# Fewer semaphore waits in TensorE's queue and two PSUM banks instead of three for the FFN's first product

## The chip, the cores and the metric

The kernel runs on the 8 cores of one Trainium2 chip. Each core does the whole layer for 2 of the 16 sequences, with its own copy of all weights, and no core talks to another. The metric is device time in microseconds (us) of the slowest core. PE is TensorE, DVE is VectorE, ACT is ScalarE, POOL is GpSimd, SP is SyncE.

## What is computed

One transformer layer over x of 16 x 2048 x 1024, in float32 at the inputs and outputs:

```python
# attention, 16 heads of 64, causal
q, k, v = split(x @ w_qkv.T)
p = softplus(q @ k.T * 64**-0.5) ** 2 * causal
attn = p / (sum(p, -1) + 1e-9)
x = layernorm(x + (attn @ v) @ w_proj.T + b_proj)
# feed-forward, 1024 -> 4096 -> 1024, weights rounded to 8 bits per tensor, LoRA of rank 16
h = gelu(x @ Wq_fc.T + b_fc + 2 * (x @ A_fc.T) @ B_fc.T)
h = h @ Wq_proj.T + b_proj + 2 * (h @ A_proj.T) @ B_proj.T
x = layernorm(x + h)
```

## The kernel before

Every engine has its own list of instructions, written by hand through one helper, `kb.op(engine, fn, waits, inc)`. For each pair in `waits` it emits one semaphore wait ahead of the instruction (line 82 of the profile's kernel), in the order of the list, so a matmul with four pairs has four wait instructions before it in PE's queue. A pair whose value is zero emits nothing. PE, DVE, ACT and POOL each count their finished work on a semaphore of their own (sPE, sDV, sAC, sPL).

**Attention, per sequence.** K and V of all 2048 rows are made first (L404, L425), and Q of the first 512 rows (L463, eight feature blocks `qf` in four PSUM banks). Then come four query blocks `j` of 512 rows. A query block is a row of jobs, one for each head and each pair of 128-row key chunks: 16 heads x 2(j+1) jobs, so 320 jobs per sequence. A job is two matmuls of scores (L532, into half `pp` of psA), exp on ACT (L542), ln(1+x) on ACT (L547), the square on DVE (L550), two masks on DVE for the last jobs of a head (L561), and two matmuls against V (L578). PE's list has V of job i-2, then scores of job i. Scores wait for exp of job i-2 (the bank), for Q (`q_ready_t`) and for K and V (`kv_ready`). After a block's jobs the output projection (L657, L662) runs in four row chunks `tc` of two halves `oh`, each followed by a layer norm and a store.

**Weights.** The two FFN matrices are read twice: once for their largest value (L732), once to be rounded (L797 to L814), both on DVE.

**FFN, 16 row tiles of 256.** `tile_prologue` loads the tile (SP), transposes it on PE in four groups of four (L877, all into psT), copies each group out on DVE (L882), and makes the LoRA input u (L894, L903). Then for f = 0 to 31: `emit_fc(f)` is 8 matmuls of 256 columns and one of 16 rows (L927, L935) into a PSUM bank; `emit_gelu(f)` is one activation on ACT (L944); `emit_proj_u2(f)` is 4 matmuls of 512 columns into the four banks of psA and one into psU (L974, L982). PE's list reads fc(f), proj(f-1), fc(f+1), proj(f), and so on. fc goes to psO, psBC, psT in turn; fc(f) waits for the gelu three before it (`psF_free`), for u (`u_ready`), for the rounded weights of its quarter (`qfc_gate`), and, where it writes psT, for the copy of the transposes. proj(f) waits for gelu(f). At f = 1 the list of DVE, ACT and POOL gets the layer norm of the tile before, and proj(0) first waits (L962) until DVE has read psA.

Of the kernel before, what the change touches and what calls it, by code (L numbers as in the profile page):

```python
# [21 lines left out]
CC = C // 128  # L22
# [85 lines left out]
def build_program():  # L108
# [27 lines left out]
    with es:  # L136
# [5 lines left out]
        sDV = Sem(es, nc, "sDV")  # L142
        sAC = Sem(es, nc, "sAC")
# [23 lines left out]
        psO = es.enter_context(nc.psum_tensor("psO", [128, 512], F32))  # L167
# [48 lines left out]
        with esA:  # L216
# [173 lines left out]
            for s in range(SEQ):  # L390
# [62 lines left out]
                for j in range(4):  # L453
                    q0 = base + j * 512
                    if j == 0:
                        xtq_ready = load_xT(q0, tag="R2a")
                        region("R2b")
                        for qf in range(CC):
                            bank = qf % 4
                            w = [(sDV, xtq_ready), (sDV, st["psA_free"][bank]),  # L460
                                 (sAC, st.get("exp_bank", [0, 0])[bank // 2])]
                            for cc in range(CC):
                                kb.op("tensor", lambda E, bank=bank, cc=cc, qf=qf: E.matmul(  # L463
                                    psA[:, bank * 512:(bank + 1) * 512],
                                    a_wqkv[:, cc * 3 * C + qf * 128: cc * 3 * C + (qf + 1) * 128],
                                    a_xT[:, cc * 512:(cc + 1) * 512],
                                    start=(cc == 0), stop=(cc == CC - 1)),
                                    waits=(w if cc == 0 else []),
                                    inc=(sPE if cc == CC - 1 else None))
                                if cc == 0:  # L470
                                    w = []
                            st["xT_rd"] = sPE.n
                            vq = kb.op("vector", lambda E, bank=bank, qf=qf: E.tensor_copy(  # L473
                                a_Q[:, qf * 512:(qf + 1) * 512],
                                psA[:, bank * 512:(bank + 1) * 512]),
                                waits=[(sPE, sPE.n)], inc=sDV)
                            st["psA_free"][bank] = vq
                            dve_fence(a_Q[:, qf * 512 + 511: qf * 512 + 512])
                        st["q_rdy"] = (sDV, sDV.n)
# [43 lines left out]
                    def emit_scores_softplus(idx):  # L523
                        h, gg = jobs[idx]
                        pb = (h % 2) * 64
                        kchunk = h // 2
                        pp = idx % 2
                        w0 = [(sAC, st.get("exp_bank", [0, 0])[pp]),
                              q_ready_t, (sDV, kv_ready)]
                        for r2 in range(2):  # L530
                            kc = 2 * gg + r2
                            kb.op("tensor", lambda E, r2=r2, kc=kc, pb=pb, kchunk=kchunk, pp=pp: E.matmul(  # L532
                                psA[:, (2 * pp + r2) * 512:(2 * pp + r2 + 1) * 512],
                                a_K[pb:pb + 64, kchunk * T + kc * 128: kchunk * T + (kc + 1) * 128],
                                a_Q[pb:pb + 64, kchunk * 512:(kchunk + 1) * 512],
                                start=True, stop=True),
                                waits=(w0 if r2 == 0 else []),
                                inc=(sPE if r2 == 1 else None))
                        scores_done = sPE.n
                        if weave and h % 2 == 1 and gg == 2 * (j + 1) - 1:  # L540
                            emit_qb_chunk(h // 2, scores_done)
                        ve = kb.op("scalar", lambda E, pp=pp: E.activation(  # L542
                            a_tE[:, :], psA[:, pp * 1024:(pp + 1) * 1024],
                            AF.Exp, scale=0.125),
                            waits=[(sPE, scores_done)], inc=sAC)
                        st.setdefault("exp_bank", [0, 0])[pp] = ve
                        vl = kb.op("scalar", lambda E: E.activation(  # L547
                            a_ph[:, :], a_tE[:, :], AF.Ln, bias=1.0),
                            waits=[(sDV, st.get("ph_sq", 0))], inc=sAC)
                        vsq = kb.op("vector", lambda E, pp=pp: E.tensor_tensor(  # L550
                            a_p2[:, pp * 1024:(pp + 1) * 1024],
                            a_ph[:, :], a_ph[:, :], ALU.mult),
                            waits=[(sAC, vl),
                                   (sPE, avpe_of[idx - 2] if idx >= 2 else 0)],
                            inc=sDV)
                        st["ph_sq"] = vsq
                        ngg = 2 * (j + 1)
                        if gg >= ngg - 2:
                            for r2 in range(2):
                                r4 = 2 * gg + r2 - 4 * j  # L560
                                vsq = kb.op("vector", lambda E, pp=pp, r2=r2, r4=r4: E.tensor_tensor(  # L561
                                    a_p2[:, pp * 1024 + r2 * 512: pp * 1024 + (r2 + 1) * 512],
                                    a_p2[:, pp * 1024 + r2 * 512: pp * 1024 + (r2 + 1) * 512],
                                    g_masks[:, 384 - 128 * r4: 896 - 128 * r4],
                                    ALU.mult), inc=sDV)
                        sq_of[idx] = vsq
# [80 lines left out]
                    for tc in range(4):  # L647
# [3 lines left out]
                        for oh in range(2):  # L651
                            ps = pair[oh]
                            wfree = [(sDV, st.get(fkeys[oh], 0))]
                            w = [(sDV, O_ready)] + wfree
                            if s == 0 and j == 0 and tc == 0:
                                w.extend(consts_waits)
                            kb.op("tensor", lambda E, ps=ps, oh=oh: E.matmul(  # L657
                                ps[:, :], g_onesb[0:1, 0:128],
                                g_bprow[0:1, oh * 512:(oh + 1) * 512],
                                start=True, stop=False), waits=w, inc=None)  # L660
                            for cc in range(CC):
                                kb.op("tensor", lambda E, ps=ps, cc=cc, tc=tc, oh=oh: E.matmul(  # L662
                                    ps[:, :],
                                    a_O[:, cc * 512 + tc * 128: cc * 512 + (tc + 1) * 128],
                                    a_wproj[:, cc * C + oh * 512: cc * C + (oh + 1) * 512],
                                    start=False, stop=(cc == CC - 1)),
                                    inc=(sPE if cc == CC - 1 else None))
                            proj_done[oh] = sPE.n
# [20 lines left out]
        with esB:  # L689
# [132 lines left out]
            def emit_p2_all():  # L822
# [17 lines left out]
                "psT_free": attn_done["dv"],  # L840
                "X1T_free": attn_done["pe"],
                "h_free": [attn_done["pe"], attn_done["pe"]],
                "psF_free": [attn_done["ac"]] * 3,
                "psT_gelu": attn_done["ac"],
                "psA_free": attn_done["dv"],
                "psU_free": attn_done["dv"],
                "ln_busy": st["ln_busy"], "ln_busy_ac": st["ln_busy_ac"],
# [9 lines left out]
            def tile_prologue(s, it):  # L857
# [3 lines left out]
                for tc in range(2):  # L861
# [7 lines left out]
                    for b2 in range(2):  # L869
                        for i4 in range(4):  # L870
                            i = b2 * 4 + i4
                            w = []
                            if i4 == 0:
                                w = [x1v[tc], (sDV, stB["psT_free"]),
                                     (sAC, stB["psT_gelu"]),
                                     (sPE, stB["X1T_free"])]
                            kb.op("tensor", lambda E, fslot=fslot, i=i, i4=i4: E.transpose(  # L877
                                psT[:, i4 * 128:(i4 + 1) * 128],
# [33 lines left out]
            for tix, (s, it) in enumerate(tiles):  # L912
                if True:
# [3 lines left out]
                    proj_state = {"first": True}  # L917

                    def emit_fc(f):
                        sl = f % 3  # L920
                        psF = (psO, psBC, psT)[sl]
                        wfc = [(sAC, stB["psF_free"][sl]), (sDV, u_ready),
                               (sDV, qfc_gate[f // CC])]
                        if sl == 2:
                            wfc.append((sDV, stB["psT_free"]))
                        for cc in range(CC):
                            kb.op("tensor", lambda E, psF=psF, cc=cc, f=f: E.matmul(  # L927
                                psF[:, 0:256],
# [10 lines left out]

                    def emit_gelu(f, fc_done):  # L940
                        pp = f % 2
                        sl = f % 3
                        psF = (psO, psBC, psT)[sl]
                        vg = kb.op("scalar", lambda E, psF=psF, pp=pp, f=f: E.activation(  # L944
                            b_h[:, pp * 256:(pp + 1) * 256], psF[:, 0:256],
                            AF.Gelu, bias=g_bfccol[:, f:f + 1]),
                            waits=[(sPE, fc_done), (sPE, stB["h_free"][pp])],
                            inc=sAC)
                        stB["psF_free"][sl] = vg
                        if sl == 2:  # L950
                            stB["psT_gelu"] = vg
                        vgf = act_fence(b_h[:, pp * 256 + 255: pp * 256 + 256])
                        gelu_done[f] = vgf

# [150 lines left out]
```

How the kernel before makes its waits and increments, by code:

```python
        def run(E, fn=fn, w=w, inc=inc, inck=inck):  # L77
            for (h, v) in w:
                if callable(v):
                    v = v()
                if v > 0:
                    E.wait_ge(h, v)
            inst = fn(E)
            if inc is not None:
                inst.then_inc(inc.h, inck)
# [22 lines left out]
def build_program():  # L108
# [932 lines left out]
                        stB["ln_busy_ac"] = st["ln_busy_ac"]  # L1041
                        stB["xo_free"] = st["xo_free"]
                        stB["sm_free"] = st["sm_free"]
                    stB["lnq"].append(epi)
            for epi_fn in stB["lnq"]:
                epi_fn()
            stB["lnq"] = []
            finals = [(s.h, s.n) for s in pOUT.sems]
            kb.raw("gpsimd", lambda E: [E.wait_ge(h, v) for (h, v) in finals if v > 0])
            kb.emit()
    return nc
```

## Time and profile before

| | us |
|---|---|
| median of 2 runs | 5692.91 (5692.19 to 5693.64) |
| the profiled execution | 5666.19 |
| its span, slowest core (core 5) | 5664.7 |
| spans of the 8 cores | 5644.9 to 5664.7 |
| PE matmul busy | 3322.6 (59%) |
| DVE busy | 1950.0 (34%) |
| ACT busy | 1832.3 (32%) |

The span has three parts: attention for both sequences up to about 3410 us, the two passes over the FFN weights up to about 4075 us, partly under the first FFN tile, and then the FFN tiles. Busy time does not count waits. A semaphore wait is an instruction of the engine's sequencer; it can stand ahead of work that the engine still has in its queue, and costs time only when the engine has run dry behind it. So the question for each wait is where it stands in time against the matmuls ahead of it.

### The profile page before, as it was taken

What the parts mean: (1) busy time and instruction counts of PE and PEld (TensorE: products, weight loads), DVE (VectorE), ACT (ScalarE), POOL (GpSimd) and SP (SyncE); (2) the same over time, 40 slices, a digit from 0 to 9 for tenths busy, and PEclk for the clock granted to TensorE, in tenths of its full rate; (3) what the DMA queues carried; (4) which work ended last, traced back from release to release, by engine and by line L of the source; (5) the groups of instructions that cost most, each with busy time, mean ns of one, the idle gap of its engine ahead of it and who ended that gap; (6) DMA issues with size and microseconds to landing.
All of it is one profiled execution on the core that took longest, in us unless ns stands there. A gap on an engine that the chain in (4) does not pass through costs nothing. (4 is left out here: it accounts for less than half of the span.)

```text
span 5664.7 us, 51086 instructions; the slowest of 8 cores (5644.9 to 5664.7 us)
## 1 busy us (share of the span) xinstructions
PE 3322.6 (59%) x12354; PEld 1138.2 (20%) x12354; DVE 1950.0 (34%) x3170; ACT 1832.3 (32%) x2257; POOL 192.4 (3%) x182
## 2 busy tenths in 40 slices
PE   0455555665665654555656660021588888788887
PEld 0121111111011211111110010000244344344443
DVE  2234333333333334333333335788810111101101
ACT  0005364664672033546646750000011111111111
POOL 0000101000000001000000000000000000000000
PEclk9976656555556866555555555555589898888898
DMA  3220101000001111000010005422100000000000
GB/s 80 79 64 14 51 9 50 6 7 33 6 5 40 45 45 53 8 26 31 7 34 5 6 13 169 132 72 73 60 31 16 23 23 16 30 16 16 30 16 16
DMA packets 91378, 205.92 MB, mean 36 GB/s; under 512 B 16823, under 2 KB 17080, under 8 KB 91100
## 3 DMA queue, kind: packets, MB, share of 16 engines
q1 hardware_dynamic: 81820, 169.09, 9.9%
q0 software_dynamic: 9280, 33.56, 1.5%
q8 instruction: 121, 1.98, 0.1%
q14 instruction: 157, 1.29, 0.1%
HBM read 168.79 MB, written 33.82 MB: 36 GB/s over the span
## 5 line engine op out<-in xcount | busy, mean ns | idle before, releaser
L550 DVE TENSOR_TENSOR a_p<-a_ph 128x1024 bf16<-128x1024 bf16 x640 | 446.0, 697 | 1319.3 <-ACT a_ph L547 1198.1
L542 ACT ACTIVATE a_tE<-psA 128x1024 f32<-128x1024 f32 x640 | 655.7, 1024 | 528.8 <-PE psA L532 498.5
L974 PE MATMUL psA<-b_Wp,b_h 128*128 128x512 bf16 x2048 | 573.6, 406 | 298.5 <-DVE b_Wp L814 276.8
L547 ACT ACTIVATE a_ph<-a_tE 128x1024 bf16<-128x1024 f32 x640 | 676.1, 1056 | 62.0 <-DVE a_p L550 2.9
L578 PE MATMUL psO<-a_p,a_V 128*65 128x512 bf16 x640 | 331.7, 621 | 518.3 <-DVE a_p L550 310.4
L532 PE MATMUL psA<-a_Q,a_K 64*128 64x512 bf16 x1280 | 634.3, 597 | 2.2 <-DVE a_Q L473 2.2
L578 PE MATMUL psU<-a_p,a_V 128*65 128x512 bf16 x640 | 314.8, 592 | 511.1 <-DVE a_p L550 272.9
L1002 DVE TENSOR_SCALAR b_u<-psU 16x256 bf16<-16x256 f32 x16 | 6.6, 412 | 1095.3 <-PE psU L982 1095.3
L404 PE MATMUL psA<-a_xT,a_wqkv 128*128 128x512 bf16 x512 | 129.0, 419 | 328.1 <-DVE a_xT L291 328.1
L944 ACT ACTIVATE b_h<-psO,g_bfccol 128x256 bf16<-128x256 f32 x176 | 83.4, 474 | 691.2 <-PE psO L935 691.2
L974 PEld LDWEIGHTS psA<-b_Wp,b_h 128*128 128x128 bf16 x2048 | 164.8, 100 | 513.3 <-issue 350.5
L927 PE MATMUL psO<-b_X1T,b_Wfc 128*128 128x256 bf16 x1408 | 208.6, 297 | 72.6 <-DVE b_Wfc L814 60.0
L561 DVE TENSOR_TENSOR a_p<-a_p,g_masks 128x512 bf16<-128x512 bf16 x512 | 219.5, 429 | 56.8 <-DVE a_p L550 3.7
L578 PEld LDWEIGHTS psO<-a_p,a_V 128*65 128x65 bf16 x640 | 60.2, 143 | 793.9 <-issue 793.9
L944 ACT ACTIVATE b_h<-psBC,g_bfccol 128x256 bf16<-128x256 f32 x176 | 83.4, 474 | 414.2 <-PE psBC L935 414.0
L578 PEld LDWEIGHTS psU<-a_p,a_V 128*65 128x65 bf16 x640 | 64.7, 142 | 751.3 <-issue 747.2
L927 PE MATMUL psBC<-b_X1T,b_Wfc 128*128 128x256 bf16 x1408 | 203.8, 293 | 0.0
L944 ACT ACTIVATE b_h<-psT,g_bfccol 128x256 bf16<-128x256 f32 x160 | 75.8, 474 | 386.9 <-PE psT L935 385.5
L927 PE MATMUL psT<-b_X1T,b_Wfc 128*128 128x256 bf16 x1280 | 186.9, 295 | 0.0
L365 ACT ACTIVATE g_sm<-g_sm 128x1 f32<-128x1 f32 x64 | 13.0, 203 | 530.2 <-DVE g_sm L361 530.0
L601 ACT ACTIVATE g_rec<-g_rec 1x512 f32<-1x512 f32 x128 | 80.5, 629 | 311.4 <-DVE g_rec L596 311.4
L532 PEld LDWEIGHTS psA<-a_Q,a_K 64*128 64x128 bf16 x1280 | 80.9, 105 | 497.0 <-issue 495.3
(102 smaller groups left out, 3340.1 us busy)
## 6 DMA issues: line engine op xcount, KB each, us to landing
g_wstg<-xT SPq DMA_DIRECT2D x128, 256.0 KB
a_xf<-x SPq DMA_DIRECT2D x32, 512.0 KB
g_bc<-recb SPq DMA_DIRECT2D x128, 128.0 KB
x1scr<-g_xo POOLq DMA_DIRECT2D x32, 512.0 KB, 4.3
b_ws<-wfcT SPq DMA_DIRECT2D x64, 256.0 KB
b_ws<-wpF SPq DMA_DIRECT2D x64, 256.0 KB
b_x1f<-x1scr SPq DMA_DIRECT2D x32, 512.0 KB
b_ws<-wfcT SPq DMA_DIRECT2D x32, 512.0 KB
```

Of the source, the lines that this page charges most:

```text
L365: v7 = kb.op("scalar", lambda E: E.activation(g_sm[:, 5:6], g_sm[:, 4:5], AF.Ln), waits=[(sDV, v6f)], inc=sAC)
L404: kb.op("tensor", lambda E, bank=bank, cc=cc, kf=kf: E.matmul(psA[:, bank * 512:(bank + 1) * 512], a_wqkv[:, cc * 3 * C + C + kf * 128: cc ...
L532: kb.op("tensor", lambda E, r2=r2, kc=kc, pb=pb, kchunk=kchunk, pp=pp: E.matmul(psA[:, (2 * pp + r2) * 512:(2 * pp + r2 + 1) * 512], a_K[p ...
L542: ve = kb.op("scalar", lambda E, pp=pp: E.activation(a_tE[:, :], psA[:, pp * 1024:(pp + 1) * 1024], AF.Exp, scale=0.125), waits=[(sPE, sco ...
L547: vl = kb.op("scalar", lambda E: E.activation(a_ph[:, :], a_tE[:, :], AF.Ln, bias=1.0), waits=[(sDV, st.get("ph_sq", 0))], inc=sAC)
L550: vsq = kb.op("vector", lambda E, pp=pp: E.tensor_tensor(a_p2[:, pp * 1024:(pp + 1) * 1024], a_ph[:, :], a_ph[:, :], ALU.mult), waits=[(sA ...
L561: vsq = kb.op("vector", lambda E, pp=pp, r2=r2, r4=r4: E.tensor_tensor(a_p2[:, pp * 1024 + r2 * 512: pp * 1024 + (r2 + 1) * 512], a_p2[:, ...
L578: kb.op("tensor", lambda E, kc=kc, r2=r2, h=h, pp=pp, psAV=psAV: E.matmul(psAV[0:65, :], a_V[:, kc * (H * 65) + h * 65: kc * (H * 65) + (h ...
L601: vl1 = kb.op("scalar", lambda E: E.activation(g_rec[0:1, 512:1024], g_rec[0:1, 0:512], AF.Ln), waits=[(sDV, vr1)], inc=sAC)
L927: kb.op("tensor", lambda E, psF=psF, cc=cc, f=f: E.matmul(psF[:, 0:256], b_Wfc[:, cc * FF + f * 128: cc * FF + (f + 1) * 128], b_X1T[:, cc ...
L944: vg = kb.op("scalar", lambda E, psF=psF, pp=pp, f=f: E.activation(b_h[:, pp * 256:(pp + 1) * 256], psF[:, 0:256], AF.Gelu, bias=g_bfccol[ ...
L974: kb.op("tensor", lambda E, q=q, tc2=tc2, oh=oh, pp=pp, f=f: E.matmul(psA[:, q * 512:(q + 1) * 512], b_h[:, pp * 256 + tc2 * 128: pp * 256 ...
```

## The change

Only waits of PE change, and the PSUM bank of fc. The matmuls, their order, all DMAs and all other engines' lists stay as they are, except that fc and its gelu use other banks.

- Q (L463): the wait for the transposed x stays only on the first of eight blocks, and there it is last.
- Scores (L532): the waits for Q and for K and V stay only on the first two jobs of a query block.
- Output projection (L657): the wait for O stays only on the first of eight groups, and there it is last.
- fc (L927): u only at f = 0, the weights only at f = 0, 8, 16, 24; the psT wait goes.
- fc and gelu: banks psO and psBC in turn, so fc(f) waits for the gelu two before it.
- Transposes (L877): the wait for the last gelu out of psT goes.

```diff
@@ Q
-                            w = [(sDV, xtq_ready), (sDV, st["psA_free"][bank]),
+                            w = [(sDV, st["psA_free"][bank]),
                                  (sAC, st.get("exp_bank", [0, 0])[bank // 2])]
+                            if qf == 0:
+                                w.append((sDV, xtq_ready))
@@ scores
-                        w0 = [(sAC, st.get("exp_bank", [0, 0])[pp]),
-                              q_ready_t, (sDV, kv_ready)]
+                        w0 = [(sAC, st.get("exp_bank", [0, 0])[pp])]
+                        if idx < 2:
+                            w0 += [q_ready_t, (sDV, kv_ready)]
@@ output projection
-                            w = [(sDV, O_ready)] + wfree
+                            w = list(wfree)
+                            if tc == 0 and oh == 0:
+                                w.append((sDV, O_ready))
@@ state of the FFN
-                "psF_free": [attn_done["ac"]] * 3,
-                "psT_gelu": attn_done["ac"],
+                "psF_free": [attn_done["ac"], attn_done["ac"]],
@@ transposes
                                 w = [x1v[tc], (sDV, stB["psT_free"]),
-                                     (sAC, stB["psT_gelu"]),
                                      (sPE, stB["X1T_free"])]
@@ emit_fc
-                        sl = f % 3
-                        psF = (psO, psBC, psT)[sl]
-                        wfc = [(sAC, stB["psF_free"][sl]), (sDV, u_ready),
-                               (sDV, qfc_gate[f // CC])]
-                        if sl == 2:
-                            wfc.append((sDV, stB["psT_free"]))
+                        pp = f % 2
+                        psF = psO if pp == 0 else psBC
+                        wfc = [(sAC, stB["psF_free"][pp])]
+                        if f == 0:
+                            wfc.append((sDV, u_ready))
+                        if f % CC == 0:
+                            wfc.append((sDV, qfc_gate[f // CC]))
@@ emit_gelu
-                        sl = f % 3
-                        psF = (psO, psBC, psT)[sl]
+                        psF = psO if pp == 0 else psBC
-                        stB["psF_free"][sl] = vg
-                        if sl == 2:
-                            stB["psT_gelu"] = vg
+                        stB["psF_free"][pp] = vg
```

## Rows read from the trace of the kernel before

**Rows 1.** The head of the page: the span of the slowest core.

```profile
span 5664.7 us, 51086 instructions; the slowest of 8 cores (5644.9 to 5664.7 us)
```

**Rows 2.** Busy time by stretch: attention, and the FFN tiles after the first.

```profile
core 5: us, PE busy (x) PEld busy (x) DVE busy (x) ACT busy (x) POOL busy (x), PEclk, DMA share, GB/s
0.00:3410.00 3410.00, 1853.54 (x4672) 432.58 (x4672) 1181.99 (x2056) 1534.94 (x1645) 108.99 (x113) 0.62 0.10 30
4075.00:5640.00 1565.00, 1332.67 (x7222) 650.86 (x7219) 223.02 (x372) 278.50 (x571) 74.31 (x60) 0.87 0.06 20
```

**Rows 3.** Instructions of line 82 in PE's queue, the whole span: the waits.

```profile
L82 PEldq EVENT_SEMAPHORE  x6249: 51/51/51, 204.3 to 5638.9; - x196
```

**Rows 4.** Timeline of a job in attention: start, length, engine, line, idle before.

```profile
1402.33 1.03 PE L578 MATMUL psO<-a_p,a_V 128*65 128x512 bf16 x2 [0.68 <-DVE a_p L550]
...
1403.30 1.03 PE L532 MATMUL psA<-a_Q,a_K 64*128 64x512 bf16 x2
...
1404.48 1.02 ACT L542 ACTIVATE a_tE<-psA 128x1024 f32<-128x1024 f32 x1 [0.51 <-PE psA L532]
```

**Rows 5.** The same job: its second matmul against V alone (timeline of 1402.97:1403.2).

```profile
1402.73 0.63 PE L578 MATMUL psO<-a_p,a_V 128*65 128x512 bf16 x1
```

**Rows 6.** Waits in PE's queue from 1402.3 to 1402.7, ahead of L532's matmuls.

```profile
L82 PEldq EVENT_SEMAPHORE  x3: 51/51/51, 1402.3 to 1402.6; - x3
```

**Rows 7.** Waits in PE's queue from 1113 to 1114.4, around a job at the full clock.

```profile
L82 PEldq EVENT_SEMAPHORE  x4: 51/51/51, 1113.9 to 1114.2; - x4
```

**Rows 8.** Timeline of that job: the weight loads of its scores.

```profile
1114.48 0.11 PEld L532 LDWEIGHTS psA<-a_Q,a_K 64*128 64x128 bf16 x2 [0.41 <-issue]
```

**Rows 9.** Timeline of a steady FFN step.

```profile
4700.32 0.28 PE L935 MATMUL psBC<-b_u,g_bfcT 16*128 16x256 bf16 x1
...
4700.81 0.47 ACT L944 ACTIVATE b_h<-psBC,g_bfccol 128x256 bf16<-128x256 f32 x1 [1.89 <-PE psBC L935]
...
4701.71 1.05 PE L927 MATMUL psT<-b_X1T,b_Wfc 128*128 128x256 bf16 x8
...
4704.07 1.05 PE L927 MATMUL psO<-b_X1T,b_Wfc 128*128 128x256 bf16 x8
```

**Rows 10.** Waits in PE's queue from 4698.9 to 4699.6; between 4699.6 and 4701.2 there is none.

```profile
L82 PEldq EVENT_SEMAPHORE  x6: 51/51/51, 4699.0 to 4699.5; - x6
```

**Rows 11.** Timeline between two FFN tiles.

```profile
4710.23 0.41 DVE L1002 TENSOR_SCALAR b_u<-psU 16x256 bf16<-16x256 f32 x1 [72.24 <-PE psU L982]
4710.76 0.55 PEld L1011 LDWEIGHTS psA<-g_bprojT,b_u 16*128 16x128 bf16 x4 [0.90 <-issue]
...
4712.57 0.69 DVE L882 CAST b_X1T<-psT 128x512 bf16<-128x512 f32 x1 [1.93 <-PE psT L877]
4713.59 0.71 PEld L877 LDWEIGHTS psT<-g_identf,b_x1f 128*128 128x128 f32 x4 [1.43 <-issue]
...
4722.59 0.41 DVE L903 TENSOR_SCALAR b_u<-psU 16x256 bf16<-16x256 f32 x1 [2.40 <-PE psU L894]
...
4723.22 1.41 PEld L927 LDWEIGHTS psO<-b_X1T,b_Wfc 128*128 128x128 bf16 x8 [1.31 <-issue]
```

**Rows 12.** Waits of PE's matmuls in 15 tiles, 4000:5600: us, times, longest.

```profile
PE psT L877 <- DVE b_X1T L882: 55.8, 45, 1.7
```

**Rows 13.** Timeline at a tile's start: the second gelu of the tile.

```profile
4741.06 0.47 ACT L944 ACTIVATE b_h<-psBC,g_bfccol 128x256 bf16<-128x256 f32 x1
...
4741.79 1.02 PE L974 MATMUL psA<-b_Wp,b_h 128*128 128x512 bf16 x4 [1.58 <-ACT b_h L944]
...
4742.95 1.67 PE L927 MATMUL psO<-b_X1T,b_Wfc 128*128 128x256 bf16 x8
```

**Rows 14.** Busy time by stretch: the longest FFN tile and the shortest; columns as in rows 2.

```profile
4089.90:4195.40 105.50, 90.99 (x481) 44.13 (x481) 14.13 (x24) 18.54 (x38) 4.96 (x4) 0.83 0.06 21
...
5229.70:5331.60 101.90, 87.17 (x480) 42.71 (x480) 14.12 (x24) 18.53 (x38) 4.95 (x4) 0.90 0.07 22
```

**Rows 15.** Busy time of a steady stretch of the FFN; columns as in rows 2.

```profile
4640.00:4700.00 60.00, 60.00 (x358) 30.31 (x358) 0.00 (x0) 11.84 (x25) 0.00 (x0) 1.00 0.04 15
```

## The prediction

> **What bounds the kernel now.** I read the head of the page first, for the span that the sum is made against [rows 1], then the stretches [rows 2]. In neither large stretch are PE's matmuls busy all the time: 1853.54 of 3410 us in attention, 1332.67 of 1565 us in the FFN. The change adds and removes no matmul, so the question is whether PE's idle time is made by the waits that go. For that I listed the wait instructions in PE's queue [rows 3]: 6249 of them, 51 ns each, and set short lists of them beside the timeline.
>
> In attention the kernel is a loop in latency. PE runs V of job i-2 at 1402.33 and scores of job i at 1403.30; exp starts at 1404.48 after ACT has idled 0.51 us for the scores; PE had idled 0.68 us for the square on DVE [rows 4]. Nothing here is waiting on a wait instruction: the three waits of the scores pass between 1402.3 and 1402.6 [rows 6], while the second V matmul starts at 1402.73 [rows 5], and the scores start 0.7 us after the last of them. In a steady FFN stretch PE is the bound: 60.00 of 60.00 us busy at a granted clock of 1.00, that is 2.4 GHz [rows 15]. The reader should see there that the sequencer is a step ahead: the waits up to 4699.5 are two of a proj and the four of the fc that starts at 4701.71, and then none passes before 4701.2 [rows 9, 10]. Only between two tiles does PE run dry, and there the waits show.
>
> **The price of one exposed wait.** Between tiles, PE starts after DVE releases it. How long after depends on how many waits stand behind the one that was released. L1011 has none behind: DVE ends at 4710.23 + 0.41 = 4710.64 and the weights load at 4710.76, 0.12 later. L927 at f = 0 has one behind (the weights gate): 4722.59 + 0.41 = 4723.00 to 4723.22, 0.22. L877 has two behind (last gelu out of psT, last reader of the transposed tile): 4712.57 + 0.69 = 4713.26 to 4713.59, 0.33 [rows 11]. So a wait that is already satisfied costs (0.33 - 0.12) / 2 = 0.105 us when nothing covers it. The six waits in a row agree: 0.5 us for five steps [rows 10].
>
> The Trainium skill (Advanced Engine Details and Errata, Network/Comms) puts reading a semaphore from the sequencer at 50 to 100 ns. By its lower end the sum below would be half; the rows show 0.105, and the sum goes by them.
>
> **The change part by part.** Counted in the program, 2486 of the 6249 waits go:
>
> - Scores: 640 jobs, less the first two of 8 query blocks, two waits each: 624 x 2 = 1248. They stand behind the wait for exp, and in front of matmuls that queue behind V's. In the job shown there is 0.7 us of cover. The cover is thinnest at the full clock, when V is short: there the last of four waits passes at 1114.2 and the scores' weights load at 1114.48 [rows 7, 8]. Cover stays, so I price them at 0. If the cover were gone: 1248 x 0.105 = 131 us.
> - fc: u at 31 of 32 steps of 16 tiles (496), weights at 28 of 32 (448), psT at 10 of 32 (160), 1104 in all. They passed 2.2 us ahead of their matmuls [rows 9, 10]. 0; without cover 1104 x 0.105 = 116 us.
> - Transposes: 4 groups x 16 tiles = 64. The wait stands right behind the release. PE's idle time before L877 was ended by DVE's copy 45 times in 15 tiles [rows 12], three of the four groups of each; the first group of each still stands behind L1011's matmuls in the queue, which covers it. 45 x 0.105 = 4.7 us. The next thing late is the copy on DVE, then u, fc(0) and the layer norm that proj(0) waits for: one chain, in which nothing else takes the time back, so all of it counts.
> - Projection: 56 waits go. Those of later groups stand in front of a wait for the layer norm, so they pass while that one blocks: 0. In the first group of each of 8 blocks, O, which comes last, now also stands last, so one wait fewer is behind it: 8 x 0.105 = 0.8 us.
> - Q: 14 waits go, of groups queued behind matmuls: 0. In the first group of each sequence the late wait moves to the end: one or two waits less behind it, at most 3 x 0.105 = 0.3 us.
> - Two banks instead of three: fc(f+2) now waits for gelu(f) instead of gelu(f-1). But in PE's list proj(f) stands before fc(f+2), and it waits for the same gelu(f). So the new wait is always satisfied when it is reached. In rows: the gelu behind the fc of 4700.32 ends at 4700.81 + 0.47 = 4701.28; the next fc but one, which would share its bank, starts at 4704.07, 2.8 us later [rows 9]. The worst place is a tile's start, where gelu(1) runs late, behind the layer norm's activations, and ends at 4741.53. PE stands at proj(1), which starts at 4741.79, and fc(3) comes at 4742.95 [rows 13]. 0 in both. No transfer and no queue of SP or POOL is touched.
>
> Sum: 4.7 + 0.8 + 0.3 = 5.8 us, about 6. Against the profiled span of 5664.7 us that gives 5659. The profiled execution's 5666.19 us is 26.7 us under the median of the runs; carried over to the median, 5692.9 - 5.8 = **5687 us**.
>
> **The rivals.**
>
> *The waits cost their full price everywhere.* That is 2486 x 0.105 = 261 us, so 5432 us. It would need the sequencer to be the bound; against it stands that PE is busy without a gap in a steady stretch with five or six waits a step [rows 10, 15].
>
> *Scores start sooner because their weights arrive sooner.* From V's first matmul to its second are 1402.73 - 1402.33 = 0.40 us, from the second to the scores 1403.30 - 1402.73 = 0.57 [rows 4, 5]. If the excess of 0.17 were owed to the late weights, 624 x 0.17 = 106 us would go: 5587 us, still within 2%. Against it: the waits are over by 1402.6 + 0.05, before V's second matmul even starts, so the scores' weights could have loaded beside it already and didn't.
>
> *The third bank did something.* If fc(3) at each tile's start were held up by one gelu: 16 x 0.47 = 7.5 us, which cancels the gain: 5694 us. It needs PE to reach a matmul behind one that waits, and the rows show PE idle 1.58 us before proj(1) with fc(3) behind it [rows 13].
>
> *Slower: the clock.* PE is granted 0.87 on average in the FFN [rows 2], one of two levels, 1.2 or 2.4 GHz. It falls where PE idles between tiles. A tile takes 101.9 us at 0.90 and 105.5 us at 0.83 [rows 14]; read between the two by the mean clock of 0.87, the usual tile takes 105.5 - 3.6 x 0.04 / 0.07 = 103.4. A changed rhythm can land the tiles on other patterns. If all 15 came out like the longest, 15 x 2.1 = 32 us: 5687 + 32 = 5719 us. If all came out like the shortest, 15 x 1.5 = 22 us are gained: 5665 us. To be slower by 2% (114 us), each tile would have to be 7.6 us longer, over twice the whole spread. A page speaks for this case: the Trainium skill (TensorE: Matmul & The Clock Gate, A second HAM failure mode: psum-queue depth-cycling) says that small idle gaps of PE while a kernel cycles through PSUM banks make the clock swing between its levels. The trace doesn't bear that out inside a tile, where fc cycles through three banks at a clock of 1.00 [rows 15].
>
> **How the numbers follow.** My forecast, hidden waits and about 6 us, gets 0.83. The clock rival, longer tiles, gets 0.07; the third bank 0.02; weights sooner 0.05; the full price 0.03. The range: downwards the short tiles (5665), and some us more for the attention stretch, whose clock of 0.62 is also a mixture; the cores of one execution differ by 20 us with the same program [rows 1]; I take 5655. Upwards the long tiles: 5720. The cases of weights sooner and of the full price, 0.08 together, stay outside. A change of 2% (114 us) is about what a measurement of this kernel can tell from no change. Faster by more than that: the full price, and nothing else, 0.03. Slower by more: 0.01 for a clock pattern that no row shows. Same: 0.96.
>
> **What would show it.** In the profile after, PE's queue should hold 6249 - 2486 = 3763 waits of line 82. The gap from the end of L882's copy to the load of the next transposes should be 0.22 us instead of 0.33, three times a tile. The step from fc to fc in a steady stretch should stay at 4704.07 - 4701.71 = 2.36 us, and the scores should still start 0.97 us after V. The gelu should read psO and psBC alone, 256 times each. The prediction is wrong if the scores start less than 0.97 us after V (weights sooner), if a step of the FFN changes at a clock of 1.00 (sequencer, or bank), or if the tiles' lengths move by more than 4 us.

## The result and the profile after

| | before | after |
|---|---|---|
| median, all runs | 5678.36 us (33 runs, 5663.49 to 5712.81) | 5660.24 us (34 runs, 5649.81 to 5698.48) |
| ratio | | 0.9972, 95% interval 0.9960 to 0.9985 |
| mean span of the 8 cores, profiled execution | 5654.2 us | 5648.1 us |

By the ratio the change saves 0.28% of 5678 us, 16 us (9 to 23), where 6 were forecast; it is the same within 2%. The two profiled executions differ by 6.1 us in the mean of their cores. The median of before stands at 5678 now, where two runs had shown 5693: one kernel's runs spread over 49 us here, and that matters below. Executions in a second, slower state (one die over 1% longer than the other at a lower clock, or over 1.5% above the kernel's fastest) are left out of all ratios.

The page, the groups that the change touches, and the waits in PE's queue:

```profile
span 5661.3 us, 48600 instructions; the slowest of 8 cores (5635.7 to 5661.3 us)
...
L947 ACT ACTIVATE b_h<-psO,g_bfccol 128x256 bf16<-128x256 f32 x256 | 121.9, 476 | 945.9 <-PE psO L939 944.5
...
L947 ACT ACTIVATE b_h<-psBC,g_bfccol 128x256 bf16<-128x256 f32 x256 | 121.9, 476 | 543.8 <-PE psBC L939 543.5
```

```profile
L82 PEldq EVENT_SEMAPHORE  x3763: 51/51/51, 200.1 to 5635.5; - x199
```

The gelu reads two banks, 256 times each, and 6249 - 3763 = 2486 waits are gone [rows 3]. The busy time by stretch hasn't moved against [rows 2], neither PE's nor its granted clock:

```profile
0.00:3410.00 3410.00, 1852.54 (x4672) 432.48 (x4672) 1181.24 (x2055) 1536.39 (x1645) 109.58 (x113) 0.62 0.10 30
4075.00:5640.00 1565.00, 1335.32 (x7214) 651.03 (x7214) 223.79 (x374) 279.36 (x570) 75.67 (x61) 0.87 0.06 20
```

What did change is the gap between DVE's copy and the next transposes. Timeline between two tiles (line 880 is L877 of before, 885 is L882):

```profile
4807.86 0.69 DVE L885 CAST b_X1T<-psT 128x512 bf16<-128x512 f32 x1 [1.93 <-PE psT L880]
4808.77 0.71 PEld L880 LDWEIGHTS psT<-g_identf,b_x1f 128*128 128x128 f32 x4 [1.33 <-issue]
```

The copy ends at 4808.55 and the load follows 0.22 us later, where it was 0.33 [rows 11]. The waits of PE's matmuls say the same for 15 tiles, 51.0 us where they said 55.8 [rows 12], so 4.8 us gone in 45 gaps:

```profile
PE psT L880 <- DVE b_X1T L885: 51.0, 45, 1.5
```

But the tiles did not become 4.8 us shorter. Fifteen tiles of the slowest core, first before, then after:

```profile
4089.90:5638.90 1549.00, 1325.70 (x7200) 648.80 (x7200) 211.80 (x360) 278.02 (x570) 74.31 (x60) 0.87 0.06 20
4087.40:5635.00 1547.60, 1329.95 (x7200) 649.68 (x7200) 211.80 (x360) 279.36 (x570) 74.32 (x60) 0.87 0.06 20
```

PE idles 1549.00 - 1325.70 = 223.30 us before and 1547.60 - 1329.95 = 217.65 after, 5.65 less, and is busy 4.25 us longer on the same 7200 matmuls, so the tiles lose only 1.4 us. The six cores of each profile whose matmul records are complete say the same in the mean: idle 223.8 and 217.8, busy 1325.7 and 1331.1, length 1549.5 and 1548.9. The idle time is the sure part. The busy time of single cores spreads over 16 us in the kernel before, so that it grew because of the change is not shown by this pair of profiles alone.

A steady FFN step and a job in attention, from the timeline:

```profile
4789.90 1.05 PE L931 MATMUL psO<-b_X1T,b_Wfc 128*128 128x256 bf16 x8
...
4792.26 1.05 PE L931 MATMUL psBC<-b_X1T,b_Wfc 128*128 128x256 bf16 x8
```

```profile
1426.83 1.03 PE L581 MATMUL psU<-a_p,a_V 128*65 128x512 bf16 x2 [0.74 <-DVE a_p L553]
...
1427.79 1.03 PE L535 MATMUL psA<-a_Q,a_K 64*128 64x512 bf16 x2
```

The step is still 2.36 us with two banks, and the scores still start 0.96 us after V with two waits fewer ahead of them (0.97 before [rows 4]; other jobs of the kernel before show 0.96 too).

### The profile page after: what moved, and what is told of

The parts are those of the page before. It is cut to its first block and busy times, and to the rows that moved or that the text cites. A ratio compares the mean times of both kernels' runs of the same rounds, so it can differ in the third digit from the quotient of the medians.

```text
span 5661.3 us, 48600 instructions; the slowest of 8 cores (5635.7 to 5661.3 us)
## 1 busy us (share of the span) xinstructions
PE 3324.5 (59%) x12354; PEld 1138.4 (20%) x12354; DVE 1949.8 (34%) x3170; ACT 1835.2 (32%) x2257; POOL 193.4 (3%) x182
## 5 line engine op out<-in xcount | busy, mean ns | idle before, releaser
L947 ACT ACTIVATE b_h<-psO,g_bfccol 128x256 bf16<-128x256 f32 x256 | 121.9, 476 | 945.9 <-PE psO L939 944.5
L931 PE MATMUL psO<-b_X1T,b_Wfc 128*128 128x256 bf16 x2048 | 304.3, 298 | 72.7 <-DVE b_Wfc L819 60.0
L947 ACT ACTIVATE b_h<-psBC,g_bfccol 128x256 bf16<-128x256 f32 x256 | 121.9, 476 | 543.8 <-PE psBC L939 543.5
L931 PE MATMUL psBC<-b_X1T,b_Wfc 128*128 128x256 bf16 x2048 | 295.9, 293 | 0.0
L931 PEld LDWEIGHTS psO<-b_X1T,b_Wfc 128*128 128x128 bf16 x2048 | 193.9, 105 | 143.6 <-issue 86.8
L931 PEld LDWEIGHTS psBC<-b_X1T,b_Wfc 128*128 128x128 bf16 x2048 | 191.1, 104 | 63.0 <-issue 8.1
```

The source lines that it names most:

```text
L931: kb.op("tensor", lambda E, psF=psF, cc=cc, f=f: E.matmul(psF[:, 0:256], b_Wfc[:, cc * FF + f * 128: cc * FF + (f + 1) * 128], b_X1T[:, cc ...
```

## The experiments

Two questions are open. Are the hidden waits really free, or is something of the 16 us theirs? And is the surplus of 10 us over the forecast an effect of the change at all? All ratios are against runs of the kernel before on the same chip.

**The change's two parts, the change again, and the same kernel again.** *waits_only* has three banks and trims the waits of Q, scores, projection and fc. It drops fc's wait for psT too, which its expectation below says it keeps: its PE queue holds 3827 waits, so 6249 - 3827 = 2422 are gone and not 2262, and only the 64 gelu waits of the transposes stay. *banks_only* has two banks and drops the 224 waits that go with psT, of which 160 are the same ones:

```diff
 # waits_only, in emit_fc (three banks stay); Q, scores, projection as in the change
-                        wfc = [(sAC, stB["psF_free"][sl]), (sDV, u_ready),
-                               (sDV, qfc_gate[f // CC])]
-                        if sl == 2:
-                            wfc.append((sDV, stB["psT_free"]))
+                        wfc = [(sAC, stB["psF_free"][sl])]
+                        if f == 0:
+                            wfc.append((sDV, u_ready))
+                        if f % CC == 0:
+                            wfc.append((sDV, qfc_gate[f // CC]))
```

```diff
 # banks_only, in emit_fc, emit_gelu and the transposes
-                        sl = f % 3
-                        psF = (psO, psBC, psT)[sl]
+                        sl = f % 2
+                        psF = (psO, psBC)[sl]
-                        if sl == 2:
-                            wfc.append((sDV, stB["psT_free"]))
-                                     (sAC, stB["psT_gelu"]),
```

```diff
 # same_again: a name in the host code
-_NC_CACHE = [None]
+_NC_KEPT = [None]
```

> The changed kernel once more, beside the others. Hidden waits (45 of 64 transpose waits exposed at 0.105 us, plus 1 us): 6 us faster than before, ratio 0.999. If the 16 us of the result is a steady effect of the change: ratio 0.997, and the surplus of 10 us must stand in one of the two parts below.

> Three banks as before, but the waits of Q, scores, projection and fc are trimmed as in the change (2262 of the 2486, the psT waits and the gelu wait of the transposes stay). Hidden waits: 1 us faster, ratio 0.9998. If the surplus comes from waits in attention or in fc: 10 us faster or more, most of it in the stretch up to 3410 us.

> Two banks, no psT wait in fc, no gelu wait at the transposes; all other waits as before. Hidden waits: 4.7 us faster, gap from the copy's end to the next transposes 0.22 instead of 0.33 us. If the surplus comes from the banks or the tiles' rhythm: 10 to 15 us faster, in the stretch after 4075 us.

> The kernel before with one name of its host code changed: the same instructions. Every theory expects 0. What it shows is how far two kernels with equal instructions come apart here; if that is 5 us or more, the surplus of 10 us can't be told from it.

| | ratio | 95% interval |
|---|---|---|
| after_again | 0.9995 | 0.9973 to 1.0017 |
| waits_only | 0.9995 | 0.9977 to 1.0012 |
| banks_only | 0.9995 | 0.9972 to 1.0018 |
| same_again | 0.9993 | 0.9971 to 1.0014 |

The kernel with equal instructions comes out 4 us faster than itself, with an interval of 12 us to either side, and the change can't be told from it. So none of the four shows a gain. All their intervals hold 0 and 6 us; a gain of 10 us in one of the parts is not seen, but not excluded either (0.9977 is 13 us). The surplus of the first comparison did not come back. The mean span of all eight cores scatters less than the slowest core. Over all executions compared it moves, each time against the kernel before, by -4.6 us (give or take 6.7) in after_again, -7.3 (3.8) in waits_only, +0.6 (6.0) in banks_only and +0.3 (6.4) in same_again. So waits_only may be a few us faster than the 1 us forecast, which stays open. What makes the larger differences is in the cores' spans. In the profile of same_again the cores of the two dies, median of each:

```profile
die 0 (median of its cores): 5691.4 us, clock 0.678
die 1 (median of its cores): 5661.0 us, clock 0.682
```

The same instructions take 30 us longer at a mean clock that is 0.004 lower. Most of that lies in the FFN tiles of two cores, 0 and 1, whose 15 tiles take 1587 and 1593 us where the other six cores take 1545 to 1553. Cores 1 and 4 in the same stretch:

```profile
4200.00:5500.00 1300.00, 1112.51 (x5799) 532.50 (x5797) 180.31 (x307) 226.90 (x464) 63.93 (x52) 0.83 0.06 21
4200.00:5500.00 1300.00, 1114.55 (x6064) 545.35 (x6065) 175.50 (x298) 235.98 (x484) 62.62 (x51) 0.88 0.07 22
```

Core 1 gets 5799 matmuls done at a granted clock of 0.83, core 4 gets 6064 done at 0.88. A change of 6 us has to be read from the timeline, as above, not from the runs.

**Is a wait ahead of the scores free?** The kernel before with six, or twelve, more satisfied waits in each of 624 jobs:

```diff
                         w0 = [(sAC, st.get("exp_bank", [0, 0])[pp]),
                               q_ready_t, (sDV, kv_ready)]
+                        if idx >= 2:
+                            w0 += [(sDV, kv_ready)] * 6      # scores_plus12: * 12
```

> The kernel before with six more satisfied waits ahead of each job's scores (624 jobs, 3744 waits, 0.63 us a job). Hidden waits: the job shown has 0.7 us of cover, so nearly nothing at the low clock and 0.4 us for some 35 jobs at the full clock: 0 to 15 us slower. Full price everywhere: 393 us slower.

> The same with twelve (1.26 us a job). Hidden waits: 0.6 us a job is past the cover; two jobs are in flight in the loop, so the 624 jobs lose half of it each, about 180 us slower (150 to 370, the upper end if every job pays all of it). Full price everywhere: 786 us slower.

Measured: six, 1.0015 (0.9985 to 1.0045), 9 us (-9 to +26); twelve, 1.0289 (1.0225 to 1.0352), 164 us (128 to 200). The timeline of a job with six, and its waits (one of V, nine of the scores):

```profile
1440.48 1.03 PE L580 MATMUL psU<-a_p,a_V 128*65 128x512 bf16 x2 [0.81 <-DVE a_p L552]
1441.46 1.03 PE L534 MATMUL psA<-a_Q,a_K 64*128 64x512 bf16 x2
```

```profile
L82 PEldq EVENT_SEMAPHORE  x10: 51/51/51, 1440.4 to 1441.3; - x10
```

The last wait passes at 1441.3, just before the scores start, 0.98 us after V: the cover of 0.7 us is used up and next to nothing is lost. With twelve it is:

```profile
1454.56 1.03 PE L580 MATMUL psO<-a_p,a_V 128*65 128x512 bf16 x2
1454.66 1.02 ACT L544 ACTIVATE a_tE<-psA 128x1024 f32<-128x1024 f32 x1 [1.61 <-PE psA L534]
...
1456.20 1.01 PE L534 MATMUL psA<-a_Q,a_K 64*128 64x512 bf16 x2 [0.60 <-issue]
...
1460.71 1.02 ACT L544 ACTIVATE a_tE<-psA 128x1024 f32<-128x1024 f32 x1 [1.17 <-PE psA L534]
```

The scores start 1.64 us after V, PE idles 0.60 us for nothing but its sequencer, and two jobs take 6.05 us. So the first 3744 further waits cost 9 us, which can't be told from nothing, and the next 3744 some 155 us. The loss with twelve lies where the waits were added: from the first exp to the end of the last ln, mean of the eight cores, attention takes 3117.6 us where it took 2952.5. One price for every wait doesn't exist; there is a cover, and then there is 0.105 us.

**Is a wait ahead of fc free?** Eight more on each fc(f) for f > 0:

```diff
                                (sDV, qfc_gate[f // CC])]
+                        if f > 0:
+                            wfc += [(sDV, u_ready)] * 8
```

> The kernel before with eight more satisfied waits ahead of fc(f) for f > 0 (496 x 8 = 3968 waits, 0.84 us a step). Hidden waits: they pass more than a step ahead, the sequencer stays within the 2.36 us of a step, so 0 to 5 us slower. Full price everywhere: 417 us slower.

Measured: 1.0018 (0.9987 to 1.0049), 10 us (-7 to 28). PE's queue holds 3968 waits more, and a step from fc to fc at the full clock takes 2.37 us (2.36 before):

```profile
L82 PEldq EVENT_SEMAPHORE  x10217: 51/51/51, 203.6 to 5667.7; - x197
```

```profile
4700.70 1.05 PE L929 MATMUL psO<-b_X1T,b_Wfc 128*128 128x256 bf16 x8
...
4703.07 1.05 PE L929 MATMUL psBC<-b_X1T,b_Wfc 128*128 128x256 bf16 x8
```

Neither run is slower by its interval. In the mean span of the eight cores both come out longer, by 8 us (give or take 6) for the six at the scores and 9 (8) here, so a cost of some us is not excluded. It would be about 2% of the full price.

**Does a wait behind a release cost its price, and does the tile pay it?** Six more behind the release of each group of transposes:

```diff
                                      (sPE, stB["X1T_free"])]
+                                w += [(sPE, stB["X1T_free"])] * 6
```

> The kernel before with six more satisfied waits behind the release of each group of transposes (64 groups). If a wait behind a release costs 0.105 us and nothing takes it back: 45 x 6 x 0.105 = 28 us slower, and the gap from the copy's end to the next transposes is 0.96 us instead of 0.33. If the layer norm or the weights hide that chain: under 10 us.

Measured: 1.0074 (1.0045 to 1.0103), 42 us (26 to 59). A group in its timeline:

```profile
4856.59 0.69 DVE L883 CAST b_X1T<-psT 128x512 bf16<-128x512 f32 x1 [2.34 <-PE psT L878]
4858.24 0.72 PEld L878 LDWEIGHTS psT<-g_identf,b_x1f 128*128 128x128 f32 x4 [2.23 <-issue]
```

From the copy's end at 4857.28 to the load are 0.96 us, as expected: 0.63 more for six waits, 0.105 each. 384 waits here cost what thousands elsewhere did not. The 28 us are at the low end of the interval. Over 15 tiles of the slowest core, to be set beside the 1549.00 us of before:

```profile
4106.00:5703.00 1597.00, 1343.59 (x7200) 654.16 (x7199) 211.80 (x360) 278.71 (x570) 74.33 (x60) 0.85 0.06 20
```

The tiles take 48 us more. PE idles 1597.00 - 1343.59 = 253.4 us instead of 223.3, 30 more, close to the 28 that were priced, and is busy 18 us longer on the same 7200 matmuls, at a clock of 0.85 instead of 0.87. All eight cores show it: their 15 tiles take 1597 to 1606 us, where before they took 1542 to 1556. So the price of the waits is in the idle time, and a lower clock came on top of it. That the one caused the other is argued, not shown.

**If position is what counts, order should pay.** No wait is removed here from the changed kernel; the one that comes true last is put last. The helper appends an engine's own wait behind all others; `own_first` puts it ahead.

```diff
 # late_last_attn
-            waits = list(waits) + [(self.esem[eng], self.esem[eng].n)]
+            own = [(self.esem[eng], self.esem[eng].n)]
+            waits = own + list(waits) if own_first else list(waits) + own
 # exp
-                            waits=[(sPE, scores_done)], inc=sAC)
+                            waits=[(sPE, scores_done)], inc=sAC, own_first=True)
 # square
-                            waits=[(sAC, vl),
-                                   (sPE, avpe_of[idx - 2] if idx >= 2 else 0)],
-                            inc=sDV)
+                            waits=[(sPE, avpe_of[idx - 2] if idx >= 2 else 0),
+                                   (sAC, vl)],
+                            inc=sDV, own_first=True)
```

```diff
 # late_last_tiles: own_first=True on the copies and both LoRA scalings, and
-                                w = [x1v[tc], (sDV, stB["psT_free"]),
-                                     (sPE, stB["X1T_free"])]
+                                w = [x1v[tc], (sPE, stB["X1T_free"]),
+                                     (sDV, stB["psT_free"])]
```

*late_last_both* has both edits, *late_last_untrimmed* has both on the kernel before, with its 6249 waits.

> The changed kernel, and in attention the wait that comes true last is put last: exp on ACT waits for its own engine first and for the scores last, the square on DVE for its own engine and V's matmuls first and for ln last. No wait is taken away. If a satisfied wait costs time only behind the release: 0.06 us at exp (ACT) and 2 x 0.07 us at the square (DVE, spacing of its waits) less per pass of the loop, two jobs in flight, 640 x 0.20 / 2 = 62 us faster than the changed kernel, all before 3410 us. If the order of waits doesn't matter: 0.

> The changed kernel, and between tiles the late wait is put last: the transposes wait for DVE's copy last, the copies and the two LoRA scalings on DVE for PE last. If a satisfied wait costs time only behind the release: 45 x 0.105 (transposes) + 64 x 0.07 (copies) + 32 x 0.07 (scalings) = 11 us faster than the changed kernel, the gap from the copy's end to the next transposes 0.12 instead of 0.22 us. If the order doesn't matter: 0.

> Both of the above on the changed kernel. Additive: 73 us faster than the changed kernel, 79 us faster than before (ratio 0.986). If the shorter idle time of PE lifts the clock too: more than that.

> The kernel before, three banks and all its 6249 waits of PE, with the late wait put last in the same places. If order is what counts and not the number: within 3 us of late_last_both, since the gelu wait of the transposes then stands before the release too. If the number counts: 6 us or more slower than late_last_both.

| | ratio to before | 95% interval | us |
|---|---|---|---|
| late_last_attn | 0.9905 | 0.9884 to 0.9927 | -54 |
| late_last_tiles | 0.9952 | 0.9932 to 0.9973 | -27 |
| late_last_both | 0.9910 | 0.9890 to 0.9930 | -51 |
| late_last_untrimmed | 0.9923 | 0.9903 to 0.9943 | -44 |

Attention: 68 us were expected against before (62 and the 6 of the change), and the runs are 54 us (42 to 66) faster. Not all of that is in attention. Here are the first exp and the last ln on the slowest core of before, then of late_last_attn:

```profile
409.92 1.02 ACT L542 ACTIVATE a_tE<-psA 128x1024 f32<-128x1024 f32 x1
...
3362.78 1.06 ACT L547 ACTIVATE a_ph<-a_tE 128x1024 bf16<-128x1024 f32 x1
```

```profile
400.27 1.02 ACT L546 ACTIVATE a_tE<-psA 128x1024 f32<-128x1024 f32 x1
...
3322.53 1.06 ACT L551 ACTIVATE a_ph<-a_tE 128x1024 bf16<-128x1024 f32 x1
```

From the one's start to the other's end are 2953.9 and 2923.3 us. The same stretches for all eight cores of each profile, in the mean:

| us | start to first exp | first exp to last ln | last ln to the end of tile 1 | 15 tiles |
|---|---|---|---|---|
| before | 405.4 | 2952.5 | 720.7 | 1549.4 |
| after | 402.5 | 2951.9 | 719.0 | 1548.5 |
| late_last_attn | 398.3 | 2919.0 | 718.7 | 1549.8 |
| late_last_tiles | 396.4 | 2947.4 | 717.9 | 1548.8 |
| late_last_both | 407.5 | 2917.2 | 716.8 | 1556.3 |
| late_last_untrimmed | 405.8 | 2921.0 | 719.3 | 1553.7 |

The three kernels with the new order in attention take 2917 to 2921 us there; all others, except the one with twelve waits, take 2947 to 2963. So the order is worth about 33 us in attention, against the changed kernel, where 62 were expected. The first column differs by up to 11 us between kernels, mostly before the first changed instruction; why is not known.

What the order does to one wait can be read directly. From the end of ln to the square, before and then in late_last_attn:

```profile
1402.92 1.06 ACT L547 ACTIVATE a_ph<-a_tE 128x1024 bf16<-128x1024 f32 x1
...
1404.21 0.69 DVE L550 TENSOR_TENSOR a_p<-a_ph 128x1024 bf16<-128x1024 bf16 x1 [2.03 <-ACT a_ph L547]
```

```profile
1438.79 1.06 ACT L551 ACTIVATE a_ph<-a_tE 128x1024 bf16<-128x1024 f32 x1
...
1439.95 0.69 DVE L554 TENSOR_TENSOR a_p<-a_ph 128x1024 bf16<-128x1024 bf16 x1 [1.61 <-ACT a_ph L551]
```

It is 1404.21 - 1403.98 = 0.23 us with two waits behind the release and 1439.95 - 1439.85 = 0.10 with none, so 0.065 for each on DVE. From the start of the scores to exp it was 1404.48 - 1403.30 = 1.18 us [rows 4] with one wait behind the release and is 1.12 with none, 0.06 for one on ACT:

```profile
1436.55 1.03 PE L536 MATMUL psA<-a_Q,a_K 64*128 64x512 bf16 x2
...
1437.67 1.02 ACT L546 ACTIVATE a_tE<-psA 128x1024 f32<-128x1024 f32 x1 [0.72 <-PE psA L536]
```

The timeline of ACT in late_last_attn:

```profile
1440.57 1.02 ACT L546 ACTIVATE a_tE<-psA 128x1024 f32<-128x1024 f32 x1 [0.73 <-PE psA L536]
1441.69 1.06 ACT L551 ACTIVATE a_ph<-a_tE 128x1024 bf16<-128x1024 f32 x1
1442.89 1.02 ACT L546 ACTIVATE a_tE<-psA 128x1024 f32<-128x1024 f32 x1
...
1445.78 1.02 ACT L546 ACTIVATE a_tE<-psA 128x1024 f32<-128x1024 f32 x1 [0.72 <-PE psA L536]
```

and of ACT in the kernel before:

```profile
1422.18 1.02 ACT L542 ACTIVATE a_tE<-psA 128x1024 f32<-128x1024 f32 x1
...
1424.44 1.02 ACT L542 ACTIVATE a_tE<-psA 128x1024 f32<-128x1024 f32 x1
...
1430.29 1.02 ACT L542 ACTIVATE a_tE<-psA 128x1024 f32<-128x1024 f32 x1 [0.54 <-PE psA L532]
...
1435.69 1.02 ACT L542 ACTIVATE a_tE<-psA 128x1024 f32<-128x1024 f32 x1 [0.54 <-PE psA L532]
```

Two jobs of the loop took 1435.69 - 1430.29 = 5.40 us and now take 1445.78 - 1440.57 = 5.21: 0.19 less, where 0.20 was expected. But where exp follows ln without a gap, a job took 1424.44 - 1422.18 = 2.26 us and now takes 1442.89 - 1440.57 = 2.32. There ACT's own ln comes true last, and the reordering has put the wait for the scores behind it. Which wait is late differs from job to job, and a fixed order pays in one and costs in the other. Before, exp follows ln without a gap in 169 of a core's 640 jobs, after the reordering in about 204. The expectation gave the gain to all 640. Counted by kind of job, an estimate from these rows is (640 - 204) x 0.10 - 204 x 0.06 = 31 us, close to the 33 measured.

The tiles: 17 us were expected against before, and the runs are 27 us (15 to 39) faster. The gap, 0.33 before and 0.22 after the change, is now 4790.93 - 4790.82 = 0.11:

```profile
4790.13 0.69 DVE L886 CAST b_X1T<-psT 128x512 bf16<-128x512 f32 x1 [1.86 <-PE psT L881]
4790.93 0.46 PEld L881 LDWEIGHTS psT<-g_identf,b_x1f 128*128 128x128 f32 x4 [1.15 <-issue]
```

But 15 tiles of the slowest core are not shorter for it:

```profile
4062.40:5616.70 1554.30, 1348.36 (x7200) 654.64 (x7200) 211.66 (x360) 278.48 (x570) 74.30 (x60) 0.86 0.06 20
```

PE idles 1554.30 - 1348.36 = 205.9 us, 11.7 less than after the change, which is the 11 us of the expectation. It is busy 18.4 us longer on the same 7200 matmuls, at a clock of 0.86. In the mean of the six cores with complete records idle falls from 217.8 to 205.0, busy rises from 1331.1 to 1343.7, and the length is 1548.7 after 1548.9. So the order pays in idle time, and in the profiled execution the lower clock took all of it back. Where the 27 us of the runs come from is not shown: by the table above, 9 us of what this profile has less than that of before lie ahead of the first exp and 5 in attention, stretches that its new order does not touch.

Both together give 51 us, not 79. The table shows why the parts don't add: the part of the tiles had nothing to add in their length, and in this profile the first exp came 9 us later than in late_last_attn. Its 15 tiles look longer because of two cores, 6 and 7, with 1579 and 1587 us where the other six take 1542 to 1551. Core 7, then core 1:

```profile
4200.00:5500.00 1300.00, 1135.16 (x5930) 544.37 (x5929) 169.34 (x288) 228.51 (x468) 59.45 (x48) 0.83 0.06 20
4200.00:5500.00 1300.00, 1132.34 (x6084) 550.50 (x6081) 171.29 (x292) 232.70 (x478) 59.45 (x48) 0.86 0.06 20
```

That is the picture of same_again, so it needs no cause in this kernel; the 0.86 of the other six is that of late_last_tiles. The untrimmed kernel is 7 us behind late_last_both in the runs, in intervals of 11 us. In the profiles PE's idle time in 15 tiles is 204.5 us with all 6249 waits and 205.0 with 3763, and attention takes 2921.0 and 2917.2 us, each good to some 5 us. So once the order is right, the number of waits makes no difference that can be seen. Leaving exp's order alone and changing only the square's should be better than late_last_attn by the rows above; it wasn't run.

## Why the prediction was right, and where not

- **Hidden waits cost nothing**: shown to within some us. 3744 more ahead of the scores give 1.0015, 3968 more ahead of fc 1.0018, both with 1.000 in their interval, against 393 and 417 us at full price. The rival of the full price is dead.
- **The cover of 0.7 us in attention**: shown to be finite. Six waits (0.63 us) fit, twelve (1.26 us) don't, 164 us against 180 expected.
- **0.105 us for a wait behind a release**: shown, 0.11 saved in the gap by the change, 0.63 added by six, and PE's idle time in 15 tiles went from 223 to 218, 206 and 253 us as priced.
- **"Nothing else takes the time back, so all of it counts"**: this step of the transposes' term did not hold. Of 4.8 us gone in the gaps the tiles became 1.4 us shorter on the slowest core and 0.6 in the mean of six; with some 12 us less idle by the new order they didn't become shorter at all; with 30 us more idle they became 48 longer. PE's busy time on the same matmuls rose in all three cases, at a lower or equal granted clock. The forecast had the clock as a rival and not as a part of this term. Why the clock falls with less idle time as well as with more stays open.
- **Scores don't start sooner**: 0.96 us after V with the waits gone, 0.97 before. The excess over V's own spacing isn't owed to the waits. The forecast's sign of being wrong, less than 0.97, was set finer than the jobs scatter.
- **The third bank did nothing**: the step stays 2.36 us, banks_only is at 0.9995, and its 15 tiles take 1547.3 us in the mean of the cores, where a held-up fc(3) would have made 1549.4 some 7 us longer.
- **Order behind a release**: the small terms for Q and the projection (1.1 us) weren't run alone, but the traces show them. From DVE's end to the first projection group the load comes 0.22 us later before and 0.12 after in seven of eight blocks, and 0.65 and 0.54 in the other; to the first Q group it is 0.22 in one sequence and 0.33 in the other before, and 0.12 in both after. That is 0.8 and 0.3 us a core, as priced. Applied widely, the same rule gave 33 us in attention.
- **The sum, about 6 us**: against it stand the first comparison's 16 us (9 to 23), and 0.9995 (0.9973 to 1.0017) when the change was run again, which holds the forecast of 0.999, while 0.9972 lies just outside. The timeline shows 4.8 us gone in gaps and about 1 us in the tiles' length. The 6.1 us between the profiles in the mean of the cores look like the forecast, but 3.4 of them are there when the last K and V of the first sequence have been copied, before any changed wait, so that agreement is luck. The surplus of 10 us wasn't found in either part and stays open; a kernel with the same instructions, at 0.9993, shows that differences of some us arise without any change.
- **The clock as a rival**: it did not decide the result (0.87 before and after), but it is what limits the reading. It was lower where the tiles' idle time was cut by the new order (0.86) and where it was lengthened (0.85), on all cores, and it was 0.83 to 0.85 on a pair of cores in several profiles, the same instructions included. The second fits the forecast, which treated the clock as a matter of luck between tiles; the first doesn't.

## What to carry to other kernels

Don't count waits; ask where each stands. A satisfied wait ahead of matmuls that still have others in front of them is free until the cover is used up, and one behind the wait that is released last delays its instruction by its full time on every pass. Whether the kernel becomes shorter by that time is a second question, to be read from the length of the stretch and not from the gap. So put the wait that comes true last at the end of the list, after seeing in the timeline which one that is, because it isn't the same one in every job. And before believing a difference of 0.3%, run the kernel against itself.

## What had not been expected of the hardware

Putting waits in another order, with none removed, took 33 us out of attention, several times what removing 2486 of them gave. On DVE and ACT too a satisfied wait behind a release costs time, about 0.07 and 0.06 us. Thirteen us less idle time in 15 tiles came with 13 us more busy time of PE on the same matmuls, at a lower granted clock. And equal instructions differed by 30 us between the two dies of one execution, at 0.678 and 0.682 of the clock, because two cores had 0.83 and 0.84 in the FFN tiles where the others had 0.87 or 0.88.
